# Where a norm's factor is made: from GpSimd's power to ScalarE's Ln and Exp, in 40 norms of a four-layer Mamba stage

## The chip, the core and the metric

The kernel is one launch on one core of a Trainium2 chip. The metric is the device time of that launch in microseconds (us); the kernel before took 1812.58 us, the median of three runs (1812.49 to 1823.68). The engines are named as in the profile: PE is TensorE, PEld its weight load, DVE VectorE, ACT ScalarE, POOL GpSimd, SP SyncE (which only issues transfers here).

## The reference, cut to what matters

Eight sequences of 256 positions by 128 features pass through eight blocks, each added to its input after a norm without weights. The third block is a Mamba stack of four layers, and each layer starts with a norm of its own:

```python
def _layernorm(x, axis=-1, eps=1e-05):
    m = jnp.mean(x, axis=axis, keepdims=True)
    v = jnp.var(x, axis=axis, keepdims=True)
    return (x - m) / jnp.sqrt(v + eps)
...
for layer in range(4):                      # of _L1_attn_ref, on _layernorm(x)
    hn = layer_norm(h, ln_w, ln_b)          # (h - mu) * rsqrt(var + 1e-5) * w + b
    h = h + mamba_block(hn, ...)
...
# inside mamba_block, for each position t
h = exp(dt_t * A) * h + dt_t * B_t * u_t    # a scan along the sequence
y = sum over states of h * C_t
```

The other blocks are a spiking attention and an FP4 feed-forward ahead of the Mamba stack, and behind it a gated feed-forward, linear attention, a mixture of eight experts, a convolution-like layer and a product-key layer.

## The kernel before, in words

Work is cut into sequences: a tile is one sequence as 2 x 128 rows. Five lines of work run side by side on the same engines, and each engine has one fixed order in which it takes turns between them, written out as a string of letters with counts in the table `ORDER`: `u` is setup, `f` the Mamba front, `s` the Mamba scan, `a` and `b` two lines that carry all other blocks, for four sequences each. One letter takes one step of that line, up to the next `yield` in its function. Engines wait for each other by semaphores only, and each engine carries out its instructions strictly in this order, so an instruction that waits holds back all that stands behind it on its engine.

The Mamba stack is worked off in 32 units (8 sequences x 4 layers), two sequences in turn, so that unit k+2 continues what unit k computed. A unit is a front and a scan.

- **Front** (class `Front`): the output of unit k-2 is gated (L840), projected and added (L843); the norm; a transpose (L378, read by ACT at L383); four projections with what ACT makes of each (L915, L920, L923, L928 to L935); `dt` (L860, DVE); `dt*u` (L895, POOL). SP then spreads rows of `dt` and `dt*u` over the partitions (L1003) and B and C by way of DRAM (L870, L878).
- **Scan** (class `Scan`): eight groups. For each, ACT makes four exponentials (L1027), DVE a product into PSUM (L1044) and the scan (L1052), POOL multiplies by C (L1062) and PE adds up the states (L1081).

A norm takes these steps: `bn_stats` and `bn_aggr` on DVE (L353, L356) give mean and variance; `norm_pool` on POOL makes four small products of 128 x 2 numbers: variance plus epsilon (L362), minus the mean (L363), the power -0.5 (L365), their product (L367); `norm_act` on ACT applies the factor and the offset to the tile (L372). There are 104 norms. 40 belong to the front: one for each unit, and one more (prefix `"h"`) where a sequence enters the stack. These write the memory tile `m`; the 64 norms of the other lines write `o`. ACT's function tables come in sets that are loaded by an instruction of their own (L345, in the helper `table`), where the set held is not the one wanted; Identity and Relu need no certain set here.

Of the kernel before, what the change touches and what calls it, by code (L numbers as in the profile page):

```python
# [10 lines left out]
ALU = mybir.AluOpType  # L11
# [185 lines left out]
class Stage:  # L197
# [6 lines left out]
    def pe(self, e, n, *a):  # L204
# [5 lines left out]
        "uf3s8f3s8f3s8f2sfs7f3s8f3s8f3s8f3s8f3sas2a2s5a4f2a2sb2afsabs6b3f3sbs7b4a6f3as3asas4fa2f2s3asas2absa2sb5f3bs7b4sf"  # L210
        "b2fb2s4bs4fs2f2sfs5f2s2fs6f2afs8ba3f3a2s5a3s3a3f2s3b3s2fs3bf3b2sbs5b4a2s2fa5sf2as3as4a4b3abfa2bfs7bsb2fb8s2f3s6f"
        "a3s2as2fsa2fsa4sasasfs3f2s2b2s2b2ab2f3sbsbs4b3s2ba7f3s8a2f3as8a2b5af3as7b3sb3ab3f3s2bs4bs5f3s5a12b12a14b3a2b14a",
    "pe":
        "a23u2abab13ab2abab6a2baba3bfbfbf2afasb3aba5ba3bafa2faf3sbab3a3b2sab2fab3abafb2sfsf3sbfb2fab2abfabf3bs2ba6sbfa6bf"
        "a2fbfafsfasa3ba4sab2fba4fsbsf2bfafsfa2sfbf2bf2bsb8sb2sfb6fasfbfbf2sb2fa3f3s2f2asfsbaba3baf2a3b2fbaf2bsa4b2asfabab"
        "a2fsfabfa2fbfbasa3ba3ba3sbafab2afbabfasa3fbafbasfab2a2ba3babsabfb3a2bfbafsbfbfsbabfababsabfbasa4ba2bfa2b2afbabafa"
        "fa2fsb3ab4ab5sbfabababsafafsfaf2ab5sb4fb2a2b3f2a4f2bfas2aba3b2absfa2b4a8faf2bfbfs2a2b3aba2ba2sa4baba2fb3fafb2faf"
        "s2b2ab3fb5sba2bfabab3fab2fb2a2sbfabfsfba4sfba2ba3f2bf2sfabsb3a4b3sfaba2fbfafafbafasa2saba3b2abasabafb2afbafa2fbaf"
        "absfb2a2bababsa2ba2b2abab3a2bsbfa2ba2ba2bfa2fababfsfabfsbab2aba3ba2bsbab2fb2ab2fb3fab2f2abafa2b3asab5sa2b8sfa4ba"
        "f2bf2sfa4babsba2b2a2babsa2fa3baba3f2b4afafsa2faba2sa3b2a3bab2a2sabfa2b2afafb2sfafafa2bsab4sbfbasaba2bafsfa2fbfbf"  # L220
# [24 lines left out]
    "pool":
        "ua3b2u9ab2af2a2f2b2sfs2bs2fs5fs2as4f2s5fs2absa2s2fs3fs5fsbs5af2b2s5fs6fs5f3s2bs6faf2s5fbs3afsas4fs5fsasbs2fs2bsf"
# [8 lines left out]
def program(nc, ap):  # L255
    with ExitStack() as ctx:
# [575 lines left out]
        class Front(Stage):  # L832
# [49 lines left out]
            def pool(self, e, n, k):  # L882
# [1061 lines left out]
```

## Time and profile before

| What | us |
|---|---|
| median of three runs | 1812.58 |
| lowest, highest | 1812.49, 1823.68 |
| profiled execution, first to last instruction (span) | 1807.1 |
| median less that span | 5.5 |
| DVE busy, of the span | 1436.8 (80%) |
| PE busy | 1480.0 (82%) |
| ACT busy | 1338.4 (74%) |
| POOL busy | 1210.7 (67%) |

For the profiled execution no time but its span is given; what lies around the span in a run is taken as the difference to the median, 5.5 us. The profile is of one execution. Its rows give busy time of an engine, the mean duration of an instruction in ns, and the idle time of the engine ahead of it with the engine that ended it. Three stretches differ: up to 110 us no scan runs; from 110 to 1576 us the 32 units' scans run; after that only the last two sequences go through the remaining blocks.

### The profile page before, as it was taken

How to read it: one execution, taken by the hardware profiler on the slowest of the kernel's cores; microseconds unless marked ns; L12 is line 12 of the kernel's file. 1: busy time of each engine (PE TensorE's matmuls, PEld its weight loads, DVE VectorE, ACT ScalarE, POOL GpSimd, SP SyncE). 2: the span in 40 equal slices, each digit the busy share in tenths (PEclk: the TensorE clock that was granted, in tenths of full speed). 3: DMA queues.
4: the chain of work that ended last, by engine and by line, in shares of the span. 5: the costliest groups of instructions: out<-in, count | busy, mean ns of one | idle time of the engine just before them, and what ended most of it. 6: DMA issues, size and time to landing. Idle time of an engine off the chain costs nothing.

```text
span 1807.1 us, 27511 instructions
## 1 busy us (share of the span) xinstructions
PE 1480.0 (82%) x9545; PEld 1061.4 (59%) x9545; DVE 1436.8 (80%) x2200; ACT 1338.4 (74%) x2742; POOL 1210.7 (67%) x999
## 2 busy tenths in 40 slices
PE   5677677667899996676879999689899977899975
PEld 2343333345677775444557777566677755677854
DVE  4679999999988899889998778887998998611154
ACT  4468657757998887786788878798998887744453
POOL 4148659876777688886667667887778978800055
PEclk9678768778999998687999999899999988899987
DMA  5023412523443542221444543242544513122200
GB/s 198 1 71 72 117 39 82 117 71 107 128 135 95 173 117 58 71 71 39 117 119 127 147 121 93 59 137 72 162 106 136 158 47 92 47 83 74 99 1 6
DMA packets 84585, 170.10 MB, mean 94 GB/s; under 512 B 9440, under 2 KB 14944, under 8 KB 84064
## 3 DMA queue, kind: packets, MB, share of 16 engines
q1 hardware_dynamic: 84448, 168.36, 33.4%
q8 instruction: 76, 1.25, 0.3%
q14 instruction: 61, 0.50, 0.1%
HBM read 99.11 MB, written 2.10 MB: 56 GB/s over the span
## 4 chain that ended last, share of the span: by engine, by line
PE 46%; DVE 21%; ACT 17%; POOL 8%; issue 5%; DMA 2%; SPq 0%; DVEq 0%; POOLq 0%; ACTq 0%
DVE m L1052 9%; ACT m L1027 5%; PE ps L1444 5%; PE ps L966 5%; PE ps L1456 5%; DVE dtuB L1044 4%; ACT L345 4%; PE ps L1081 3%; PE ps L1183 3%; PE ps L1315 3%; POOL o L1670 2%; POOL o L1665 2%; PE ps L713 2%; ACT o L670 2%; PE ps L700 2%
## 5 line engine op out<-in xcount | busy, mean ns | idle before, releaser
L1062 POOL TENSOR_TENSOR m<-m 128x1024 f32<-128x1024 f32 x256 | 768.9, 3008 | 84.8 <-DVE m L1052 84.4
L1052 DVE TENSOR_TENSOR_SCAN m<-m,dtuB 128x1024 f32<-128x1024 f32 x256 | 584.9, 2285 | 18.6 <-ACT m L1027 5.6
L1027 ACT ACTIVATE m<-m,Aneg 128x255 f32<-128x255 f32 x1024 | 427.6, 497 | 24.5 <-DMA m<-m 23.2
L1044 DVE TENSOR_TENSOR dtuB<-m 128x1024 f32<-128x1024 f32 x256 | 342.5, 1338 | 13.1 <-DMA m<-m 5.0
L345 ACT ACT_TABLE_LOAD x188 | 241.2, 1283 | 3.3
L362 POOL TENSOR_TENSOR o<-o,mhalf 128x2 f32<-128x2 f32 x64 | 19.7, 308 | 222.1 <-DVE o L356 222.1
L1081 PE MATMUL ps<-m,w_const 128*32 128x256 f32 x2048 | 148.7, 415 | 5.7 <-POOL m L1062 5.7
L1425 ACT ACTIVATE o<-ps,w_mo 128x256 f32<-128x256 f32 x256 | 106.2, 471 | 51.0 <-PE ps L1448 50.9
L1444 PE MATMUL ps<-o 128*128 128x256 f32 x512 | 138.2, 392 | 6.8 <-ACT o L1425 5.2
L966 PE MATMUL ps<-m,wc 128*128 128x256 f32 x512 | 136.2, 425 | 6.2 <-ACT m L383 6.2
L1456 PEld LDWEIGHTS ps<-o 128*128 128x128 f32 x1024 | 128.6, 191 | 16.3 <-issue 4.9
L1456 PE MATMUL ps<-o 128*128 128x128 f32 x1024 | 136.4, 277 | 0.4 <-DMA o<-in_mox 0.3
L1768 PE MATMUL ps<-w_const,o 128*128 128x128 f32 x512 | 90.0, 340 | 55.8 <-DVE o L1636 36.1
L1183 PE MATMUL ps<-o 128*128 128x256 f32 x512 | 121.9, 385 | 10.4 <-issue 5.1
L966 PEld LDWEIGHTS ps<-m,wc 128*128 128x128 f32 x512 | 108.3, 216 | 30.6 <-ACT m L383 10.0
L1768 PEld LDWEIGHTS ps<-w_const,o 128*128 128x128 f32 x512 | 81.7, 245 | 67.6 <-ACT o L1707 45.4
L670 ACT ACTIVATE o<-ps 128x512 f32<-128x512 f32 x112 | 66.3, 593 | 68.2 <-PE ps L713 42.4
L713 PE MATMUL ps<-o 32*128 32x256 bf16 x224 | 55.9, 344 | 74.1 <-ACT o L670 60.9
L1183 PEld LDWEIGHTS ps<-o 128*128 128x128 f32 x512 | 93.2, 190 | 31.5 <-issue 14.8
L1081 PEld LDWEIGHTS ps<-m,w_const 128*32 128x32 f32 x2048 | 70.0, 118 | 70.3 <-issue 26.1
L1444 PEld LDWEIGHTS ps<-o 128*128 128x128 f32 x512 | 88.4, 190 | 26.7 <-ACT o L1425 12.6
L1670 POOL TENSOR_TENSOR o<-o 128x512 f32<-128x512 f32 x64 | 89.2, 1394 | 21.5 <-DVE o L1630 20.4
(246 smaller groups left out, 2783.8 us busy)
## 6 DMA issues: line engine op xcount, KB each, us to landing
m<-m SPq DMA_DIRECT2D x256, 256.0 KB, 4.9
m<-spread SPq DMA_DIRECT2D x64, 512.0 KB, 5.0
o<-in_mox SPq DMA_DIRECT2D x128, 256.0 KB, 3.4
o<-in_l1x SPq DMA_DIRECT2D x88, 256.0 KB, 2.9
w_mb<-in_mb SPq DMA_DIRECT2D x1, 2288.0 KB, 12.1
m<-in_cwr SPq DMA_DIRECT2D x1, 2048.0 KB, 16.0
w_l3f<-in_l3f SPq DMA_DIRECT2D x1, 1536.0 KB, 17.4
X<-in_x SPq DMA_DIRECT2D x4, 256.0 KB, 7.2
```

The source lines that it names most:

```text
L345: e.preload_act_table_set(SETS[kind])
L966: op = e.matmul(b[:, h * CH:h * CH + CH], wc[:, l, j, h * 128:h * 128 + 128], v.xT[:, j:j + CH], start=j == 0, stop=j == 3)
L1027: op = e.activation(dA[at % NA][:, j, 1:CH], R[q][:, h * CH + 1:h * CH + CH], ACT.Exp, scale=Aneg[:, l, 4 * g + j:4 * g + j + 1])
L1044: e.tensor_tensor(dtuB[:, :, :], bc(R[q][:, (2 + h) * CH:(3 + h) * CH].unsqueeze(1), 4, CH), Br[k % 2], ALU.mult).then_inc(S.dve, n.tick(f ...
L1052: e.tensor_tensor_scan(flat(G[at % NG]), flat(dA[at % NA]), flat(dtuB[:, :, :]), 0.0, ALU.mult, ALU.add).then_inc(S.dve, n.tick(f"s{g}"))
L1062: e.tensor_tensor(G[at % NG], G[at % NG], Cr[k % 2], ALU.mult).then_inc(S.pool, n.tick(f"c{g}"))
L1081: op = e.matmul(S.y[32 * q:32 * q + 32, h * CH:h * CH + CH], red, G[(8 * k + g) % NG][:, j, :], start=False, stop=j == 3, skip_group_check ...
L1183: op = e.matmul(b[:, 0:CH], v.ring[(at + j) % RING][:, cut(k)], src[:, k, :], start=k == 0, stop=k == 3)
L1444: e.matmul(b[:, j * CH:j * CH + CH], v.ring[p // 2 * 2 % MRING][:, cut(p % 2 * 2 + j)], v.xT, start=j == 0, stop=False, skip_group_check=True)
L1456: op = e.matmul(a[:, cut(i)], v.hd[p % 2][:, j, cut(i)], v.ring[(p // 2 * 2 + 1) % MRING][:, cut(p % 2 * 2 + j)], start=False, stop=p == 1 ...
L1670: e.tensor_tensor(v.Em[h % 2], v.Em[h % 2], v.md, ALU.mult).then_inc(T.pool, n.tick(f"w{i}{h}"))
L1768: op = e.matmul(a[:, cut(k)], v.Em[h % 2][:, cut(k)], ident, start=h == 0 and k == 0, stop=h == 3, skip_group_check=True)
```

## The change

For the 40 norms of the front, ACT makes the factor: Ln of the variance with epsilon as the bias, then Exp of -0.5 times that. Both functions are in one table set, the one which the scan's exponentials use; ahead of Ln the helper `table` loads it if another is held. GpSimd keeps two products: minus the mean, and, once ACT's Exp is done, that times the factor. The 64 other norms stay as they were. The table `ORDER` is new on all five engines.

```diff
 ORDER = {
-        "a23u2abab13ab2abab6a2baba3bfbfbf2afasb3aba5ba3bafa2faf3sbab3a3b2sab2fab3abafb2sfsf3sbfb2fab2abfabf3bs2ba6sbfa6bf"
+        "a23u2a2b16a3b7a3b2a3b2f2bf3a2bsb3a2ba7bfa3f2a2f2sb6a5sb2fasb2ab3f2sf3sfb5fbafasbafsf2b2a4ba2sfa2ba4baf2bf3s2aba2"
...
+        def front_rs(e, n, T, v, p=""):
+            table(e, "exp")
+            e.wait_ge(T.dve, n.dve(f"{p}mv1"))
+            e.activation(v.ve, v.mv[:, :, 1], ACT.Ln, bias=mhalf[:, 2:3]).then_inc(T.act, n.tick(f"{p}ve"))
+            e.wait_ge(T.act, n.act(f"{p}ve"))
+            e.activation(v.rs, v.ve, ACT.Exp, scale=-0.5).then_inc(T.act, n.tick(f"{p}rs"))
+            yield
+
+        def front_nb(e, n, T, v, p=""):
+            e.wait_ge(T.dve, n.dve(f"{p}mv1"))
+            e.tensor_tensor(v.nb, v.mv[:, :, 0], mhalf[:, 4:6], ALU.mult).then_inc(T.pool, n.tick(f"{p}ng"))
+            e.wait_ge(T.pool, n.pool(f"{p}ng"))
+            e.wait_ge(T.act, n.act(f"{p}rs"))
             e.tensor_tensor(v.nb, v.nb, v.rs, ALU.mult).then_inc(T.pool, n.tick(f"{p}nb"))
...
@@ class Front, pool @@
                 if l == 0:
-                    norm_pool(e, n, F, v, "h")
+                    front_nb(e, n, F, v, "h")
                     yield
-                norm_pool(e, n, F, v)
+                front_nb(e, n, F, v)
                 yield
@@ class Front, act @@
                 if k == 0:
                     e.wait_ge(loaded["mb"], 16)
                     e.wait_ge(U.pe, U.at(0, "pe", "w2"))
+                    e.wait_ge(U.pool, U.at(0, "pool", "mhalf"))
                 if l == 0:
+                    yield from front_rs(e, n, F, v, "h")
                     norm_act(e, n, F, v, X2(UNITS[k][0]), v.hs, "h")
                     yield
+                yield from front_rs(e, n, F, v)
                 norm_act(e, n, F, v, v.hs, v.xn)
```

In the changed kernel lines stand elsewhere: Ln is L371 and Exp L373, minus the mean L378, the offset L381, the norm's application L386, a table load L344, the scan's exponentials L1044, POOL's multiply by C L1079 and `dt*u` L909.

The first place is POOL at the norm of unit 28, whose four products `m` stood behind the scan multiplies (L1062) of unit 26 and `dt*u` (L895) of unit 27. Before:

```order
L1062 TENSOR_TENSOR m<-m 128x1024 x3
L895 TENSOR_TENSOR m<-m 128x512
L362 TENSOR_TENSOR m<-m,mhalf 128x2
L363 TENSOR_TENSOR m<-m,mhalf 128x2
L365 TENSOR_TENSOR m<-m,mhalf 128x2
L367 TENSOR_TENSOR m<-m 128x2
L425 COPY o_vz<-o 128x2x4x8 x4
L1062 TENSOR_TENSOR m<-m 128x1024 x5
L895 TENSOR_TENSOR m<-m 128x512
L1062 TENSOR_TENSOR m<-m 128x1024 x4
```

The same place in the changed kernel:

```order
L1079 TENSOR_TENSOR m<-m 128x1024 x5
L909 TENSOR_TENSOR m<-m 128x512
L378 TENSOR_TENSOR m<-m,mhalf 128x2
L381 TENSOR_TENSOR m<-m 128x2
L439 COPY o_vz<-o 128x2x4x8 x4
L1079 TENSOR_TENSOR m<-m 128x1024 x4
L909 TENSOR_TENSOR m<-m 128x512
L1079 TENSOR_TENSOR m<-m 128x1024 x5
```

Two of the four products are gone, and the next `dt*u` stands behind four scan multiplies where it stood behind five. The same move by one multiply is found at 14 of the 32 `dt*u`, and the opposite one at one.

The second place is ACT at the same norm of unit 28, between exponentials of the scan (L1027, then L1044) and work of the linear attention (L1269, then L1286). Before:

```order
L1027 ACTIVATE m<-m,Aneg 128x255 x4
L1269 ACTIVATE o<-ps 128x512
L372 ACTIVATE m<-m 128x128 x2
L1425 ACTIVATE o<-ps,w_mo 128x256 x2
L1027 ACTIVATE m<-m,Aneg 128x255 x4
```

And in the changed kernel:

```order
L1044 ACTIVATE m<-m,Aneg 128x255 x4
L371 ACTIVATE m<-m,mhalf 128x2
L373 ACTIVATE m<-m 128x2
L386 ACTIVATE m<-m 128x128 x2
L1286 ACTIVATE o<-ps 128x512
L397 ACTIVATE m<-ps,w_mb 128x256
```

Ln, Exp and the application now follow each other directly, with nothing between Exp and the application that would cover POOL's product. At 15 of the 40 norms nothing stands there; at the others some work of other lines does.

The third place is ACT at the entering norm of unit 25, between a gelu line (L1152, then L1169) and the product-key layer's silu (L1707, then L1724). Before:

```order
L345 ACT_TABLE_LOAD
L1152 ACTIVATE o<-ps,w_l1f 128x256 x2
L345 ACT_TABLE_LOAD
L1707 ACTIVATE o<-o 128x512 x2
L372 ACTIVATE m<-X,m 128x128 x2
L1715 ACTIVATE o<-o 128x256
L345 ACT_TABLE_LOAD
```

And in the changed kernel:

```order
L344 ACT_TABLE_LOAD
L1169 ACTIVATE o<-ps,w_l1f 128x256 x2
L344 ACT_TABLE_LOAD
L371 ACTIVATE m<-m,mhalf 128x2
L373 ACTIVATE m<-m 128x2
L344 ACT_TABLE_LOAD
L1724 ACTIVATE o<-o 128x512
L386 ACTIVATE m<-X,m 128x128 x2
```

A load of the exp set now stands directly ahead of Ln, and another behind Exp, where the norm needed none. A load stands directly ahead of Ln at 10 of the 40 norms; the whole program has 202 loads at that line where it had 188. The work that DVE does ahead of the end of each unit's scans is, instruction for instruction, the same at 25 of the 32 units and differs at the others by a few small ones.

## Rows read from the trace of the kernel before

**Rows 1.** The page: the span, and busy time of each engine.

```profile
span 1807.1 us, 27511 instructions
PE 1480.0 (82%) x9545; PEld 1061.4 (59%) x9545; DVE 1436.8 (80%) x2200; ACT 1338.4 (74%) x2742; POOL 1210.7 (67%) x999
```

**Rows 2.** Busy time by stretch: us, then PE, PEld, DVE, ACT, POOL, clock, DMA.

```profile
395.00:750.00 355.00, 304.13 (x2024) 230.47 (x2024) 319.75 (x421) 294.00 (x623) 276.69 (x204) 0.92 0.42 117
...
1140.00:1340.00 200.00, 169.06 (x1112) 129.20 (x1113) 174.23 (x284) 175.99 (x345) 155.37 (x134) 0.96 0.35 98
...
110.00:1576.00 1466.00, 1211.37 (x7991) 866.08 (x7990) 1309.86 (x1793) 1178.69 (x2424) 1114.67 (x827) 0.90 0.37 101
```

**Rows 3.** The chain that ended last, by engine, from the page.

```profile
PE 46%; DVE 21%; ACT 17%; POOL 8%; issue 5%; DMA 2%; SPq 0%; DVEq 0%; POOLq 0%; ACTq 0%
```

**Rows 4.** DVE's waits, 110 to 1576 us: total, times, longest.

```profile
DVE m L860 <- ACT ps L935: 8.7, 7, 3.4
...
DVE dtuB L1044 <- DMA m<-m: 5.0, 5, 1.8
...
DVE dtuB L1044 <- DMA m<-spread: 1.4, 1, 1.4
```

**Rows 5.** Groups of instructions: POOL's four products of the front's norms.

```profile
L365 POOL TENSOR_TENSOR m<-m,mhalf 128x2 f32<-128x2 f32 x40 | 29.7, 743 | 0.0
...
L367 POOL TENSOR_TENSOR m<-m 128x2 f32<-128x2 f32 x40 | 15.4, 386 | 3.1
...
L362 POOL TENSOR_TENSOR m<-m,mhalf 128x2 f32<-128x2 f32 x40 | 13.1, 329 | 81.4 <-DVE m L356 81.4
...
L363 POOL TENSOR_TENSOR m<-m,mhalf 128x2 f32<-128x2 f32 x40 | 8.8, 221 | 0.0
```

**Rows 6.** Timeline of POOL at a norm of unit 21: start, us, instruction.

```profile
997.82 0.20 POOL L362 TENSOR_TENSOR m<-m,mhalf 128x2 f32<-128x2 f32 x1
...
998.89 0.19 POOL L367 TENSOR_TENSOR m<-m 128x2 f32<-128x2 f32 x1
```

**Rows 7.** Timeline at the norm of unit 28, all engines.

```profile
1339.25 0.30 DVE L356 BATCH_NORM_AGGREGATE m<-m 128x2 f32<-128x6 f32 x2
...
1339.63 0.19 POOL L362 TENSOR_TENSOR m<-m,mhalf 128x2 f32<-128x2 f32 x1 [3.38 <-DVE m L356]
...
1339.93 0.69 POOL L365 TENSOR_TENSOR m<-m,mhalf 128x2 f32<-128x2 f32 x1
1340.45 1.23 DVE L1044 TENSOR_TENSOR dtuB<-m 128x1024 f32<-128x1024 f32 x1 [0.90 <-DMA m<-m]
1340.70 1.04 POOL L367 TENSOR_TENSOR m<-m 128x2 f32<-128x2 f32 x1
...
1341.77 0.88 ACT L372 ACTIVATE m<-m 128x128 f32<-128x128 f32 x2
```

**Rows 8.** Single lines: ACT's smallest function calls, ns min/median/max.

```profile
L579 ACT ACTIVATE asg<-w_l3a x1: 203/203/203, 37.8 to 37.8; 128x1 f32<-128x1 f32 x1
...
L1698 ACT ACTIVATE o<-o x16: 256/256/262, 676.2 to 1783.7; 128x64 f32<-128x64 f32 x16
```

**Rows 9.** Groups of instructions: ACT's table loads.

```profile
L345 ACT ACT_TABLE_LOAD x188 | 241.2, 1283 | 3.3
```

**Rows 10.** Timeline of ACT around one table load.

```profile
1205.31 0.84 ACT L1152 ACTIVATE o<-ps,w_l1f 128x256 f32<-128x256 f32 x2
1206.16 1.28 ACT L345 ACT_TABLE_LOAD   x1
1207.46 1.33 ACT L1707 ACTIVATE o<-o 128x512 f32<-128x512 f32 x2
```

**Rows 11.** ACT's waits over the span: the front's norms for POOL.

```profile
ACT m L372 <- POOL m L367: 13.0, 18, 2.0
```

More of the change, by code:

```diff
@@ L209 @@
     "sp":
[L210 to L212 removed]
+        "uf3s8f3s8f3s8fsf2s7f3s9f2s7f2s2f2s6f2s8f2sfa3s3fs4a6f3asb2s2as5b4f2bs8fb4a5fsf2s7a4f3sa3s5b2asab2a2sbf2b3s6b2s2f2"
@@ L216 @@
[L216 to L220, printed above, removed]
@@ new lines @@
+        "f2bsbasb2ab2a5sb3abfb3ab2fsb2fbfa2fb2fab3a4bsb5a2b7sfa5bsf2bf3a4basb2a3b2a2b2safa4b2a3safb2fb2fa2fafabsa6b2a4b3a2"
+        "sfa2sab3afb2af3a2fb2a3sb4sa2fab3a4f2s2fbfbfab2a2sfab3fa2bfb2fsf2b2a4b2sba4b3sbafa2b2sf2b2fb2fa2fabsa2b10sfb5sfb2f"
+        "sfaf2bab5absbsafb6f2a2fba4fasfba2ba5bsfbsb3aba5b2a5b4asa2ba5b2ab2asa2faba3bab2a2b2a3ba3bababa2b3a2b2a5b2a2b2a2ba"
+        "b2abab3a2b3ab3ababa2baba5babab3ab2a2bab2a2b2ab5ab7ab12a2ba2ba3b5a2b2a5b4a2b3a3b5",
+    "dve":
+        "a8u3ba2b7au2aua7b3a2fb2fba7b5fbfbs5fs3b2sb4sbfs9as2fs3f2a2s8fa2f3as9as2a4bfs4b2a2s3ba2bfba5sf2s8bs2b4fs8fsfbfs2ab"
+        "s8a2b2f2a3f2b5s10fs10fas2af2s3as7bfafabf2s2fsbs6as7fab2f3bs2aba2fs2ab4s7fb2s7ba2fsbf2a3s4babs5fs7fs4fafs2a2b2as3b"
+        "sbs2fbsbsfs2f2s13f2bf2b2s4bs8a2s3a2fsas2asfaf2s13fa6fa3s3fafba2bs10a4b2a5fbs3a3sb2s3a2bfbf2a3fa4bsbs2b2sb3s4bsfb2"
+        "s5b2fb2sb5sas2ba2f2b2sa2fab2s4b7as2as3fa3fs2f2asas8ba2sb2s2afs2ab3fsf2s4bs6bsb3sa2fb2s4fa2babfafs2b2s7fs7as2fa2f2"
+        "sb2as5b4sfs11fsf2s6b4sfs3a2s3fa2f2as2a2s8a2fa7sas3a2sf2sb2fsfb2a9bs3ab2asfas3a2s4asa2b2ab3fbf2b3s6bfbsa2sbs5b6a4f"
+        "b2sb4s3b2s2f3s2asb2sa2s2bsbafs10f3s5b2s7f2b3fbfs10fs9fsbf2sb2s2bs4fs8fs2f2s10fa2safasaf2s3a2b2s8ba3bsa5bababfa2s3"
+        "a6fa3fsb2ab4a2sb2s2a2s2bs3ba2ba2bsbs3b8s2a2b3safa2fab6a4b10a7b3ab2a2b2a7b4abab4a4ba2b2a4bab5ab6ab",
@@ new lines @@
+    "act":
+        "a11ua5ba4u3ab4ab10a3b5aba2bfafafafb2f2bf3abab2a2bsf2as2asabafsfbfa4f4bsbs2ab2sa4s3b3s2ab3f3basf2sf2sbsfbfb2fs2ba2"
+        "sfabf3sba3s3a2basa2sa2sbaf3s2b2f4a3bs2aba3bs4a5fsfsb2safsbf4asaf3sbs2f2asfbfs2bsb2sb3s2bs2b2absfb3f2bs2fbf3bfsfa2"
+        "safs4fsfsbf4asfabsba2fbafafs2fsafa2b3faf2s3a2bsa2b3s2a2sfa3fa2fafb2fs2afsfab2asa2s2ab2asasasb2fafb2fsasafabfab3a"
+        "f2b2sab2a3s2b2sbfbfsafbs2fbfsbsaf2ab3saf2asabfbasas2bsbfabf2asfa2b2sab2sbsabs2ba2sa2f2bfs2af3asfbab2sbabasba2fs2b"
+        "fsbfs2a3f2abf2sa2ba3s2babs2b2a3fbfbsfba2fa2sa4sfb3f4a2b2sbasbsasba4babsas2b2abfbf4bfb2a3s2bfbf2b6s2a2b2asbfbabf2a"
+        "b3s4bfa3bfsf2aba3s2bsaba2sf3s2bfa2f3b3sba2bsa3s3b2a2baf3abfafsafs2afas2ab2asab2as2ab2fab2f2asbfafab2fbasb3afabsab"
+        "s2bab2s2ba2bs2basf2abafsbas2fabf2b2fab3a2s3abasbabf2bfabsfabafsfabfa3babsbabasb2sba3safafb2s2f3asbf3a2bfa3sbas2ba"
+        "b2a2ba2babs3a2ba2fbfa4fsbf2b2s2bsfbafa2faba2fa3sab2a2b2ababs3a2bfasbfbabfs2f2b2a2f2b2a2s2b2s4b2afb2sasaf2s2fabf2"
+        "b3fa2b4sf2bfs3bfafbfsbfbas2bas2ba2b2s4bf3sb2faf2abfabsbsb3sbs4bfab2f2s2f2bf2sb2abasasbaf2b2sfs2asafab2a2fas2abf2a"
+        "ba3b2a4bs2b2a2b2a4s3ab2a5b3abs2a2baba2ba2bsb2a2b2a7b2a2b2aba2b2a3b2ab3a2b2a2bab3ab3a2b3ab2ab4ababa2babab3a2bab3ab"
+        "ab2ab3ab4a3b2ababa2b4a3b2aba3b2ab3a2bab2a3b6",
@@ L250 @@
+        "s5afs3a3s2fs6fa9sabfs3bs2a4fa3ba3bs3asf2a2b2sb4s2b4fs4b6sb3abf2bs2b2s3fs2fas5fbs4fs2afbs4fsas3fs4afs2b2s2fs5fs2b"
+        "s2fs3a2fa2s6fa9s2asbfsfba5ba4sabs2afs3b5fsb5fsas4ab4fb6s2bfas4fs5fs2bs5f2bs4fs5fbs4fs4fs5fas2a2fsabs4bsa4ba5bafs2"
+        "a10b3sab7s5b9abs2ba2b3a4b4a10b9a3ba7b10",
 }
```

36 lines of the change are left out of this document (9 added, 27 removed).

## The prediction

> **What bounds the kernel now.** I read the page's busy times first, then the busy times by stretch, the chain that ended last, DVE's waits, and at last the norm itself in the timeline. No engine fills the span: PE is busy for 82% of it, DVE for 80%, ACT for 74%, POOL for 67% [rows 1]. The stretches tell more. From 110 to 1576 us, where the scans run, DVE is busy for 1309.86 of 1466 us, 89%, and ACT for 1178.69 us, 80% [rows 2]. So the middle is held by DVE, with 156 us of idle time in it, and every other engine has some slack; the last 231 us hold none of the front's norms. There are exceptions inside the middle: from 1140 to 1340 us ACT is the busiest engine with 175.99 of 200 us, just ahead of DVE's 174.23 [rows 2]. The chain that ended last fits a kernel without one bound: PE 46%, DVE 21%, ACT 17%, POOL 8% [rows 3]. These shares say what a microsecond more or less on an engine has been worth here on average, which is far less than a microsecond.
>
> How much does DVE wait for the front, of which the norm is a part? Its product `dt` waited 8.7 us in 7 places for the last step of ACT, and the scan's first product 5.0 us in 5 places for the spread rows, and 1.4 us in one for B [rows 4]. That makes 13 places and 15.1 us. In the other units the scans of the other sequence, and work of the lines a and b, cover the front. This is the ceiling for what a shorter norm can give directly.
>
> **The change part by part.** *The norm's way from variance to factor.* Where nothing disturbs POOL its four products take 1.26 us: the first starts at 997.82, the last starts at 998.89 and takes 0.19 [rows 6]. Their mean durations are 329, 221, 743 and 386 ns, 1.68 us in all [rows 5]; the difference is mostly DVE in the way. The timeline shows one such case: the last product begins at 1340.70 and takes 1.04 us instead of 0.19, and it ends just as DVE's product, which had begun at 1340.45 and took 1.23, does [rows 7]. The new way is Ln, Exp, and one product on POOL, the other being done beside Ln. No row shows Ln or Exp of 128x2. The nearest are a sigmoid of 128x1 with 203 ns and an Exp of 128x64 with 256 ns [rows 8]; these are my bounds, and I take 230 ns for each. The product remains exposed to DVE: 190 ns undisturbed [rows 6], 386 on average [rows 5]. The hand-over from POOL to ACT costs 0.03 us (1340.70 + 1.04 to 1341.77), that from DVE to POOL 0.08 (1339.55 to 1339.63) [rows 7]; the new way has one crossing more, for which I take 0.05. Undisturbed this gives 2 x 0.23 + 0.05 + 0.19 = 0.70 us against 1.26, on average 2 x 0.23 + 0.05 + 0.39 = 0.90 against 1.68: a saving of 0.56 to 0.78 us a norm, and I take 0.6. At 10 of the 40 norms a table load of 1283 ns [rows 9] now stands directly ahead of Ln; where ACT doesn't reach it before the variance is ready, it eats the saving twice over, so I count these ten as nothing. What pays is where DVE waits for the front: 13 places x 0.6 us x 30/40 = 5.9 us gained. Bounds: none, if what is late next is the C multiply or the transfer, and all 15.1 us of these waits.
>
> *ACT's added work.* 80 calls of 230 ns are 18.4 us, and 14 more table loads of 1283 ns are 18.0 us: 36.4 us. In the middle ACT has 1466 - 1178.69 = 287 us of idle time to hide that in, but its order is fixed and its idle time lies in small pieces. By ACT's share of the chain, 17% [rows 3], 36.4 us cost 6.2 us. Bounds: nothing, if all fits into idle time, and the full 36.4 us, where PE and DVE wait right behind. What ACT stands still for at the norm changes little: before, it waited 13.0 us in 18 places for POOL's last product [rows 11]; now it waits at up to 15 norms for about 0.05 + 0.39 + 0.03 us, 7 us at most.
>
> For table loads the trace shows this: one of 1.28 us starts 0.01 us after the ACTIVATE ahead of it ended, and the next ACTIVATE begins 0.02 us behind it, at 1207.46 [rows 10]. The Trainium skill has a rule that speaks against this change: "ScalarE: Activation LUTs", section "What ACT_TABLE_LOAD costs", puts every switch to another set at about 2.66 us, 1283 ns of load and some 1380 ns of drain. By that the 14 loads would cost 37 us instead of 18, ACT's bill would be 55.6 us, and the sum would come out 3.3 us later, still no change that can be measured. The trace agrees with the load and shows no drain, so the sum goes by the row.
>
> *POOL's work taken away.* 40 additions and 40 powers: 13.1 + 29.7 us [rows 5], 42.8 us. By POOL's share of the chain, 8% [rows 3], that gives back 3.4 us. Part of it is illusory: POOL carries out its queue in order, so its last product now waits for ACT's Exp, and behind it stand scan multiplies and `dt*u`. If ACT comes late, POOL stands still for it as long as it used to calculate. Bounds: 0 and, with POOL in the way of everything, 42.8 us.
>
> *The new order.* It moves no work between stages: DVE's instructions ahead of the end of a unit's scans are the same set at 25 of 32 units, so the last scan and the tail behind it have the same work before them as they had. What moves are single steps by about one scan group. The one move with a direction is `dt*u`, one scan multiply earlier in POOL's queue at 14 units; what it can shorten is the 5.0 us that DVE waited for spread rows [rows 4], counted above already. I take the order as zero, and bound it by the waits of DVE for the front, 15 us either way.
>
> **The sum.** -5.9 + 6.2 - 3.4 = -3.1 us on the profiled span of 1807.1 us [rows 1], 1804.0 us. The span lies 5.5 us under the median of the runs shown; with these, 1809.5 us. A change of over 1% of this kernel is over 18 us, which is about what its measurement can tell from no change; I forecast one that it can't tell.
>
> **The rivals.** *The front's latency was on the path everywhere (faster).* Each sequence's unit follows its own last one, and two sequences alternate; if the recurrence and not DVE sets the pace, all 40 norms pay. At the upper saving of 0.78 us this gives 31 us, less ACT's 6.2: 1812.6 - 25 = about 1788 us. For it speaks that POOL's and ACT's parts of the norm do appear among the waits [rows 7, 11]; against it that DVE is 89% busy in the middle and waits for the front for only 15.1 us in all [rows 2, 4]. Chance 0.14.
>
> *ACT pays in full (slower).* From 395 to 750 us ACT has 61 us idle of 355 [rows 2], in pieces, and the order places about half of the added calls and loads between the ends of units 7 and 15, roughly this stretch. In its fixed order every load pushes back the copies and exponentials behind it, for which PE waits, and POOL waits in the queue for Exp. The point from which it decides is where the added time on ACT exceeds the idle pieces between two hand-overs, as it does at once from 1140 to 1340 us, where ACT is the busiest engine already [rows 2]. Its price is 36.4 us less the 5.9 that the front saves: 1812.6 + 30.5 = about 1843 us. Against it speaks that only 17% of the chain ran over ACT [rows 3]. Chance 0.13.
>
> *POOL isn't relieved, because it now waits where it calculated.* Then the 3.4 us are missing, and the front gains less, perhaps half: -3 + 6.2 gives 1816 us, no change to a measurement. Chance 0.20.
>
> **How the numbers follow.** My forecast has 0.53, POOL's rival 0.20; both lie within 1%, together 0.73. Faster by over 1% has 0.14 and slower by over 1% 0.13. The likeliest time is 1809.5 us. The range is to leave out the farther half of each rival. The lower end: all of DVE's waits for the front and POOL's share gone, 1812.6 - 15.1 - 3.4 = 1794.1, and from there two thirds of the way to the first rival's 1788, 1790 us. The upper end: half of ACT's bill with nothing gained by the front, 1812.6 + 18.2 = 1830.8, and a little of the way from there to 1843, 1833 us.
>
> **What would show it.** Right: Ln and Exp at 200 to 260 ns each; POOL some 43 us less busy, ACT some 36 us more, DVE unchanged; from the variance to the application of the norm about 0.6 us less than before; the last scan's end and the tail each within some 10 us of before. The first step is wrong if the scans begin earlier in unit after unit, and the gain exceeds 15 us; the second if idle time of PE or DVE that ends with ACT grows by more than about 10 us; the third if POOL's idle time that ends with ACT's Exp is as large as the 43 us that it saved. The whole is wrong if the units' scans drift by more than a group, 3.6 us, at places where no norm stands: then it is the order that decides.

## The result, and the profile after

The changed kernel takes 2040.82 us, the median of four runs (2032.24 to 2049.84); the kernel before took 1814.73 us beside it (1812.49 to 1823.68). The ratio is 1.1241, with a 95% interval of 1.1207 to 1.1275: 226 us slower. The forecast was 1809.5 us, its range ended at 1833, and neither held.

The page of the changed kernel, its span and busy times, answers to [rows 1], and its chain by engine to [rows 3]:

```profile
span 2047.8 us, 27569 instructions
...
PE 1594.0 (78%) x9545; PEld 1127.5 (55%) x9545; DVE 1462.5 (71%) x2200; ACT 1378.3 (67%) x2836; POOL 1151.2 (56%) x919
...
PE 53%; ACT 24%; DVE 8%; POOL 6%; issue 4%; DMA 2%; SPq 2%; DVEq 0%; POOLq 0%; ACTq 0%
```

The engines that the change touches moved as was foreseen: ACT is busy for 39.9 us more than in [rows 1] (36.4 forecast), POOL for 59.5 us less (42.8 forecast). DVE, which was to stay as it was, is busy for 25.7 us more, 20.6 of them in the scan's products. None of these makes 226 us. PE has the same 9545 instructions, yet is busy for 114 us more. Every engine's share of the span fell, so much of the time lies in waits, and the chain moved from DVE (21% to 8%) to PE and ACT.

Where was it lost? Busy times by stretch of the changed kernel (us, then PE, PEld, DVE, ACT, POOL, clock, DMA); the first is the 32 units' scans, [rows 2]'s last row, the second the tail:

```profile
110.00:1812.00 1702.00, 1324.78 (x8017) 929.13 (x8018) 1342.04 (x1803) 1221.88 (x2525) 1060.32 (x757) 0.83 0.32 88
1812.00:2047.00 235.00, 197.03 (x1209) 161.16 (x1208) 63.21 (x240) 107.85 (x216) 65.85 (x98) 0.90 0.16 50
```

The tail takes 235 us where it took 231 (1576 to 1807). The stretch of the scans takes 1702 us instead of 1466 for nearly the same work. The last scan of units 0, 15 and 31 in DVE's timeline (start, us, instruction), in the kernel before:

```profile
145.75 2.29 DVE L1052 TENSOR_TENSOR_SCAN m<-m,dtuB 128x1024 f32<-128x1024 f32 x1
...
790.16 2.29 DVE L1052 TENSOR_TENSOR_SCAN m<-m,dtuB 128x1024 f32<-128x1024 f32 x1 [1.48 <-issue]
...
1573.74 2.27 DVE L1052 TENSOR_TENSOR_SCAN m<-m,dtuB 128x1024 f32<-128x1024 f32 x1
```

and in the changed kernel:

```profile
167.81 2.29 DVE L1069 TENSOR_TENSOR_SCAN m<-m,dtuB 128x1024 f32<-128x1024 f32 x1
...
905.50 2.29 DVE L1069 TENSOR_TENSOR_SCAN m<-m,dtuB 128x1024 f32<-128x1024 f32 x1
...
1809.54 2.29 DVE L1069 TENSOR_TENSOR_SCAN m<-m,dtuB 128x1024 f32<-128x1024 f32 x1
```

The delay is 22 us at the end of unit 0, 115 at unit 15 and 236 at unit 31: some 7 us a unit (1.4 to 17), with no unit in which it shrinks, and at unit 0 already more than the 15 us by which the prediction bounded the whole order. The groups of the norm in the changed kernel show what it costs by itself (times, busy us, mean ns | idle ahead, what ended it), against [rows 5, 8, 9]:

```profile
L344 ACT ACT_TABLE_LOAD x202 | 259.2, 1283 | 3.6
L371 ACT ACTIVATE m<-m,mhalf 128x2 f32<-128x2 f32 x40 | 11.7, 291 | 17.6 <-DVE m L355 17.5
L373 ACT ACTIVATE m<-m 128x2 f32<-128x2 f32 x40 | 8.1, 203 | 1.3
...
L378 POOL TENSOR_TENSOR m<-m,mhalf 128x2 f32<-128x2 f32 x40 | 18.2, 454 | 121.2 <-DVE m L355 121.2
L381 POOL TENSOR_TENSOR m<-m 128x2 f32<-128x2 f32 x40 | 10.5, 262 | 52.6 <-ACT m L373 51.6
```

And DVE's waits over the span (total, times, longest), against [rows 4]:

```profile
DVE m L1069 <- ACT m L1044: 38.8, 21, 8.6
DVE m L874 <- ACT ps L952: 36.2, 19, 5.4
```

The front's `dt` (L874) now waits 36.2 us in 19 places for ACT's last step, where it waited 9.0 in 8 over the whole span (8.7 in 7 of them in the stretch of [rows 4]). The scan itself waits 38.8 us for its exponentials, where it waited 5.6. These are two of many pairs that grew. So I had two suspects: the new order, and the norm on ACT.

### The profile page after: what moved, and what is told of

Read it like the earlier page. It is cut to its first block, busy times and chain, and to the rows that moved or that the text cites. A ratio compares the mean times of both kernels' runs of the same rounds, so it can differ in the third digit from the quotient of the medians.

```text
span 2047.8 us, 27569 instructions
## 1 busy us (share of the span) xinstructions
PE 1594.0 (78%) x9545; PEld 1127.5 (55%) x9545; DVE 1462.5 (71%) x2200; ACT 1378.3 (67%) x2836; POOL 1151.2 (56%) x919
## 4 chain that ended last, share of the span: by engine, by line
PE 53%; ACT 24%; DVE 8%; POOL 6%; issue 4%; DMA 2%; SPq 2%; DVEq 0%; POOLq 0%; ACTq 0%
ACT m L1044 6%; PE ps L983 5%; ACT L344 5%; PE ps L1461 4%; PE ps L1098 4%; PE ps L1785 4%; PE ps L1200 4%; PE ps L1332 3%; PE ps L1473 3%; PE ps L714 2%; DVE m L1069 2%; ACT o L684 2%; POOL m L1079 2%; PE ps L727 2%; PE ps L1343 2%
## 5 line engine op out<-in xcount | busy, mean ns | idle before, releaser
L1079 POOL TENSOR_TENSOR m<-m 128x1024 f32<-128x1024 f32 x256 | 752.5, 2949 | 149.1 <-DVE m L1069 135.9
L1069 DVE TENSOR_TENSOR_SCAN m<-m,dtuB 128x1024 f32<-128x1024 f32 x256 | 584.8, 2285 | 70.5 <-ACT m L1044 38.8
L1044 ACT ACTIVATE m<-m,Aneg 128x255 f32<-128x255 f32 x1024 | 426.5, 497 | 26.4 <-DMA m<-m 13.8
L1061 DVE TENSOR_TENSOR dtuB<-m 128x1024 f32<-128x1024 f32 x256 | 363.1, 1418 | 15.4 <-DMA m<-m 8.1
L344 ACT ACT_TABLE_LOAD x202 | 259.2, 1283 | 3.6
L1098 PE MATMUL ps<-m,w_const 128*32 128x256 f32 x2048 | 154.6, 431 | 10.2 <-POOL m L1079 10.0
L983 PE MATMUL ps<-m,wc 128*128 128x256 f32 x512 | 144.6, 444 | 15.1 <-ACT m L397 15.1
L1461 PE MATMUL ps<-o 128*128 128x256 f32 x512 | 142.7, 402 | 13.4 <-ACT o L1442 10.7
L1200 PE MATMUL ps<-o 128*128 128x256 f32 x512 | 135.2, 419 | 20.0 <-DMA o<-in_l1x 10.4
L1785 PE MATMUL ps<-w_const,o 128*128 128x128 f32 x512 | 100.4, 373 | 60.4 <-DVE o L1653 40.9
L1473 PEld LDWEIGHTS ps<-o 128*128 128x128 f32 x1024 | 134.5, 197 | 18.7 <-issue 6.2
L1473 PE MATMUL ps<-o 128*128 128x128 f32 x1024 | 141.5, 283 | 0.3
L983 PEld LDWEIGHTS ps<-m,wc 128*128 128x128 f32 x512 | 113.8, 228 | 42.0 <-ACT m L397 19.7
L1785 PEld LDWEIGHTS ps<-w_const,o 128*128 128x128 f32 x512 | 93.5, 278 | 68.3 <-ACT o L1724 51.7
L1200 PEld LDWEIGHTS ps<-o 128*128 128x128 f32 x512 | 103.9, 210 | 44.7 <-issue 13.6
L727 PE MATMUL ps<-o 32*128 32x256 bf16 x224 | 59.5, 359 | 86.7 <-ACT o L684 73.4
L1461 PEld LDWEIGHTS ps<-o 128*128 128x128 f32 x512 | 90.5, 195 | 34.2 <-ACT o L1442 20.0
```

The costliest lines, as they stand in the source:

```text
L344: e.preload_act_table_set(SETS[kind])
L983: op = e.matmul(b[:, h * CH:h * CH + CH], wc[:, l, j, h * 128:h * 128 + 128], v.xT[:, j:j + CH], start=j == 0, stop=j == 3)
L1044: op = e.activation(dA[at % NA][:, j, 1:CH], R[q][:, h * CH + 1:h * CH + CH], ACT.Exp, scale=Aneg[:, l, 4 * g + j:4 * g + j + 1])
L1061: e.tensor_tensor(dtuB[:, :, :], bc(R[q][:, (2 + h) * CH:(3 + h) * CH].unsqueeze(1), 4, CH), Br[k % 2], ALU.mult).then_inc(S.dve, n.tick(f ...
L1069: e.tensor_tensor_scan(flat(G[at % NG]), flat(dA[at % NA]), flat(dtuB[:, :, :]), 0.0, ALU.mult, ALU.add).then_inc(S.dve, n.tick(f"s{g}"))
L1079: e.tensor_tensor(G[at % NG], G[at % NG], Cr[k % 2], ALU.mult).then_inc(S.pool, n.tick(f"c{g}"))
```

## The experiments

Each run was timed beside the kernel before on the same chip; differences in us are between these medians.

**The order and the norm, apart.** The first kernel keeps the changed kernel's `ORDER` and computes the norm as before; ACT's step for Ln and Exp is left empty:

```diff
         def front_rs(e, n, T, v, p=""):
-            table(e, "exp")
-            e.wait_ge(T.dve, n.dve(f"{p}mv1"))
-            e.activation(v.ve, v.mv[:, :, 1], ACT.Ln, bias=mhalf[:, 2:3]).then_inc(T.act, n.tick(f"{p}ve"))
-            e.wait_ge(T.act, n.act(f"{p}ve"))
-            e.activation(v.rs, v.ve, ACT.Exp, scale=-0.5).then_inc(T.act, n.tick(f"{p}rs"))
             yield
...
-                front_nb(e, n, F, v)
+                norm_pool(e, n, F, v)
```

> The changed kernel's order of work on all engines, with the norm of before: GpSimd makes epsilon and power again, and ScalarE's step for Ln and Exp stays in the order as an empty one (so the result is the same, by the old way). Theory A, the new order itself costs the time: about 2000 to 2060 us, as the changed kernel's 2041, and each unit of the scan again some 5 to 8 us longer than before. Theory B, Ln and Exp on ScalarE cost it (ScalarE stands at Ln for the variance, and GpSimd for Exp): the time falls back to 1800 to 1840 us. If each has a part, something between, and the part can be read off.

Measured: 2023.87 us, ratio 1.1164 (1.1096 to 1.1233), 207 us more than before, as theory A had it. The last scans of units 0, 15 and 31 in this kernel:

```profile
169.88 2.29 DVE L1063 TENSOR_TENSOR_SCAN m<-m,dtuB 128x1024 f32<-128x1024 f32 x1
...
891.51 2.29 DVE L1063 TENSOR_TENSOR_SCAN m<-m,dtuB 128x1024 f32<-128x1024 f32 x1
...
1782.15 2.29 DVE L1063 TENSOR_TENSOR_SCAN m<-m,dtuB 128x1024 f32<-128x1024 f32 x1
```

They are 24, 101 and 208 us late against the kernel before: the same drift from unit to unit, with a norm that is the same as there.

The second keeps the order of before and takes the new norm, its 40 steps on ACT put in as `f` where the trace of before has the variance ready:

```diff
         def norm_dve(e, n, T, v, src, p=""):
...
+        def front_rs(e, n, T, v, p=""):
+            table(e, "exp")
...
-                norm_pool(e, n, F, v)
+                front_nb(e, n, F, v)
...
+                yield from front_rs(e, n, F, v)
                 norm_act(e, n, F, v, v.hs, v.xn)
```

> The order of before on all engines, with the changed kernel's norm: Ln and Exp are put into ScalarE's order of before at the place where, in the trace of before, the variance was ready; nothing else moves. Theory A, the new order costs the time: within some 20 us of before, 1800 to 1835 us. Theory B, Ln and Exp on ScalarE cost it: well over 1900 us, up to the changed kernel's 2041.

Measured: 1840.02 us, ratio 1.0137 (1.0088 to 1.0186), 5 us above theory A's range and far from B's. The order makes 207 of the 226 us; the norm makes 23 in the old order. In the new one it is some 19 (226 less 207), hardly clear of noise, since the intervals of the two ratios overlap. In the old order, too, the new norm costs time rather than gaining it. The waits of that kernel (total, times, longest) show where ACT now waits for the variance and POOL for the factor:

```profile
ACT m L372 <- DVE m L356: 11.3, 9, 5.0
...
POOL m L382 <- ACT m L374: 26.2, 27, 2.3
```

And DVE's waits for the front in it, the three of [rows 4]:

```profile
DVE m L875 <- ACT ps L953: 9.7, 12, 3.4
...
DVE dtuB L1062 <- DMA m<-m: 5.7, 6, 2.2
...
DVE dtuB L1062 <- DMA m<-spread: 1.5, 1, 1.5
```

They come to 16.9 us over the span, where the kernel before has 15.4 over its own: no gain from a shorter norm. The norm's way isn't shorter, either. From the end of the variance (L356) to the start of the norm's application it takes 138.6 us over the 40 norms in this trace and 116.7 in that of before, 0.55 us more a norm. Only the shortest way fell, from 1.37 to 1.06 us.

**The norm's bill.** The kernel before, with only the table loads that the second kernel needs (206 instead of 188), ahead of the same 40 places:

```diff
+        def front_rs(e, n, T, v, p=""):
+            table(e, "exp")
+            yield
```

> The order and the norm of before; only the loads of the exp table set are added where the run with the old order and the new norm had them (18 more than before), without Ln and Exp, and GpSimd makes the factor as before. If the loads are what ScalarE's new task costs, 1835 to 1842 us, like that run's 1840; if it is the small calls and the waits for variance and Exp, 1815 to 1822 us; by their share of the chain (17%) 1821 us.

Measured: 1828.25 us, ratio 1.0070 (1.0042 to 1.0098). This lies between the ranges that were set for loads and for calls and waits. 18 loads of 1283 ns are 23.1 us of ACT's time, of which 12.2 reach the end (7.6 to 17.8 by the interval); 10.9 of the 23 us are left for the calls and the waits, 1 to 21 with the noise of both runs. The prediction counted 17%; the loads alone pay about 53%. Most of what they take stands in the norm's way: from variance to application the 40 norms need 134.7 us in this trace, 18.0 more than before, though the norm is the old one.

**Which part of the order?** From here on the kernel is that of before, norm included, and only `ORDER` differs. First the turns of one or several engines were put as the changed kernel has them. Some pairs had to stay where another engine's old order needs them: of 807 pairs of PE's turns that stand the other way round 75 stayed, of ACT's 767 92, of DVE's 454 13. One piece of each table, of PE, ACT, DVE and POOL:

```diff
-        a9u2abab13ab2abab6a2baba3b
+        a9u2a2b16a3b7a3b2a3b
...
-        a17bua3u3ab6ab6ab2a2b4
+        a11ua5ba4u3ab4ab10a3b4
...
-        a6u3ba3b7uaua2ua5b3a2fbfb2a7
+        a6u3ba2b7au2aua7b3a2fb2fba7
...
-        ua3b2u9ab2af2a2f2b2sfs2bs2fs5fs2as4
+        ua3b2u4au4b2auf3ba2f2s2b2s2fs7fas5
```

PE's turns:

> The kernel before with PE's turns alone moved to the new order: by exchanges of neighbouring turns as far as the waits of the other engines allow (of 807 pairs of turns that stand the other way round in the two orders, 75 stay as before). The norm is the old one. Theory C, the loss comes from PE and ACT taking longer runs of turns of one line, so that each hand-over between them is waited for: a large part of the loss, 1900 to 2010 us. Theory D, it comes from the order of scans, of GpSimd and of the transfers: 1810 to 1840 us.

ACT's turns:

> The kernel before with ACT's turns alone moved to the new order in the same way (of 767 pairs 92 stay as before). Theory C: a large part of the loss, 1900 to 2010 us. Theory D: 1810 to 1840 us.

Those of DVE, POOL and SP:

> The kernel before with the new turns of DVE (13 of 454 pairs as before), GpSimd and SyncE (all), while PE and ACT keep theirs. Theory C: 1810 to 1850 us. Theory D: most of the loss, 1950 to 2024 us.

Those of PE and ACT together:

> The kernel before with the new turns of PE and ACT together (8 of 1574 pairs as before), while DVE, GpSimd and SyncE keep theirs. Theory C: most of the loss, 1960 to 2024 us; if it is less than the sum of the losses with PE alone and ACT alone, the mismatch between engines was a part of those. Theory D: 1810 to 1850 us.

Those of POOL and SP:

> The kernel before with the new turns of GpSimd (118 pairs the other way round) and SyncE (556 pairs), while PE, DVE and ACT keep theirs. If transfers or GpSimd's multiplies, standing elsewhere, are what cost 196 us together with DVE's turns: over 1900 us. If it is DVE's turns: 1810 to 1850 us. Theory E: 1840 to 1900 us.

| Turns of the changed kernel on | us | ratio (95%) | more than before, us |
|---|---|---|---|
| PE | 2112.20 | 1.1616 (1.1580 to 1.1652) | 295 |
| ACT | 2131.02 | 1.1720 (1.1603 to 1.1836) | 314 |
| PE and ACT | 2087.30 | 1.1479 (1.1435 to 1.1523) | 270 |
| DVE, POOL, SP | 2013.76 | 1.1075 (1.1008 to 1.1141) | 196 |
| POOL, SP | 1933.98 | 1.0648 (1.0604 to 1.0692) | 118 |
| all five | 2023.87 | 1.1164 (1.1096 to 1.1233) | 207 |

No engine is the culprit: every part costs, 118 to 314 us where the whole costs 207, PE or ACT alone more than the whole, and the parts don't add up. PE, ACT and the two together lie above all ranges that I had set for them. My two ideas, that long runs of one line on PE and ACT do the harm, or that it is done by DVE's, POOL's and SP's order with the transfers, fall as sole causes. What the table does fit is that each engine's order suits the others', and the durations, and that a mismatch is paid for; this is argued from the sums, not shown.

**Is it this order, or any other one?** In the next kernel all turns of line `a` on PE, DVE, ACT and POOL are placed as if that line ran 2 us earlier (803 pairs); in the one after it 271 pairs of neighbouring turns, picked at random, are exchanged (81 on PE, 77 on ACT, 56 on SP, 45 on DVE, 12 on POOL), a tenth of the 2702 pairs that the change turns. A piece of PE's table of the one, and of ACT's of the other:

```diff
-        a11u2abab13ab2abab6a2baba2
+        a11ua2ub13a2b3ab7a4b2a
...
-        ab5a2babafafafb2fbf2afbab2a2safabas2abs2fabaf
+        ab5a2baba2f2afb2fbf2afbab2a2safabas2abs2fabfa
```

> The kernel before, its norm unchanged; on PE, DVE, ACT and GpSimd all turns of line a are put where they would stand if that line ran 2 us earlier against the others than it does in the trace of before (803 pairs of turns stand the other way round, against 2146 in the new order on these engines). The four engines are thus moved together, as one plan. Theory E, the order of before fits the real durations and any other order of about its kind costs, whichever it is: 1870 to 2000 us. Theory G, the new order has a fault of its own: 1805 to 1840 us.

Measured: 2046.78 us, ratio 1.1269 (1.1227 to 1.1312), 231 us more.

> The kernel before with neighbouring turns of different lines exchanged at random places, a tenth as many on each engine as separate the new order from the old (81 on PE, 45 on DVE, 77 on ACT, 12 on GpSimd, 56 on SyncE). Theory E: a cost for each exchange, 1840 to 1900 us. Theory G: under 1830 us.

Measured: 2042.13 us, ratio 1.1244 (1.1195 to 1.1293), 226 us more, 0.83 us for each exchange. Both lie above the ranges of theory E (2000 and 1900 us at most), which had the direction right and the size too small. So other orders cost as much as the new one, which needs no fault of its own to explain it; it is the order of before that does better than all that were tried. Nor does the number of pairs set the price: 271 at random cost as much as the change's 2702, of which each comes to 0.08 us. (These two also brought 33 and 17 further table loads, at most 42 and 22 us of ACT's time.)

**One exchange after the other, or all lost with the first?** Every tenth and every third of the same exchanges:

> The kernel before with every tenth of the 271 random exchanges of neighbouring turns: 27 of them (8 on PE, 8 on ACT, 6 on SP, 4 on DVE, 1 on POOL), table loads unchanged at 188. All 271 cost 226 us, 0.83 us each. If each exchange costs by itself (theory E1): 27 x 0.83 = 23 us, 1835 to 1845 us. If a few disturbances already bring the loss and more add little (theory E2, a schedule that tips over): 1880 us or more. If small numbers disappear in the slack of the engines (E3): within 9 us of before.

> The kernel before with every third of the 271 random exchanges: 90 (27 on PE, 25 on ACT, 19 on SP, 15 on DVE, 4 on POOL); they bring 7 further table loads. E1, each by itself: 90 x 0.83 = 75 us, 1880 to 1900 us. E2, tipping over: 1960 us or more. E3: under 1850 us.

| Exchanges | us | ratio (95%) | more, us | per exchange, us |
|---|---|---|---|---|
| 27 | 1836.12 | 1.0119 (1.0098 to 1.0141) | 21.6 | 0.80 |
| 90 | 1909.10 | 1.0529 (1.0503 to 1.0554) | 94.6 | 1.05 |
| 271 | 2042.13 | 1.1244 (1.1195 to 1.1293) | 226.1 | 0.83 |

In this one draw each exchange costs by itself, to within a third: the 27 lie in theory E1's range, the 90 are 9 us above it (they also brought 7 table loads, at most 9 us). One of the 27 shows how. On DVE the front's addition (L843) and a scan change places:

```diff
-        s2fs10fsf2as2
+        s2fs10f2sfas2
```

DVE's timeline there, in the kernel before (start, us, instruction [idle ahead <- what ended it]):

```profile
522.61 0.68 DVE L840 TENSOR_TENSOR m<-ps,m 128x512 f32<-128x512 f32 x1
523.21 2.28 DVE L1052 TENSOR_TENSOR_SCAN m<-m,dtuB 128x1024 f32<-128x1024 f32 x1
526.29 0.42 DVE L843 TENSOR_TENSOR m<-ps,m 128x256 f32<-128x256 f32 x1 [0.80 <-PE ps L949]
...
528.29 1.23 DVE L1044 TENSOR_TENSOR dtuB<-m 128x1024 f32<-128x1024 f32 x1
```

and in the kernel with 27 exchanges, where all lines are one less:

```profile
527.67 0.68 DVE L839 TENSOR_TENSOR m<-ps,m 128x512 f32<-128x512 f32 x1
531.34 0.42 DVE L842 TENSOR_TENSOR m<-ps,m 128x256 f32<-128x256 f32 x1 [2.99 <-PE ps L948]
531.80 2.29 DVE L1051 TENSOR_TENSOR_SCAN m<-m,dtuB 128x1024 f32<-128x1024 f32 x1
...
535.53 1.22 DVE L1043 TENSOR_TENSOR dtuB<-m 128x1024 f32<-128x1024 f32 x1
```

In both the addition begins 3.0 us after the gated output (L840) has ended, when PE has projected it (L949). Before, the scan runs in that time, and the addition then waits 0.80 us. With the two exchanged, DVE stands 2.99 us for PE, and the scan behind it then begins without a wait of its own. The gated output (L840) starts 5.06 us later than before (527.67 against 522.61), the scan 8.59 us later (531.80 against 523.21): one exchanged pair, 3.5 us, of which 2.2 are left at the next product (535.53 against 528.29, 7.24 us late). The unit's last scan ends 8.9 us late, that of the unit before it 5.1. An instruction that stands one place early holds its engine, and what stands behind it is late for all who wait for that. In this one place the rows show it; for the hundreds of pairs of the change it is argued from there and from the sums above.

**Can an order that fits be had?** If the loss is a misfit, an order fitted to the durations should give it back with the new norm. Six kernels tried that: neighbouring turns were exchanged as long as a replay of all turns with their waits and measured durations ended sooner. Pieces of PE's table, of the first and of the fourth kernel, both against the changed kernel:

```diff
-        a14u2a2b16a3b7a3b
+        a12uauab2a2b11ab2a2b8a2ba
...
-        a9u2a2b16a3b7a3b2a3b
+        a9u2abab10ab3a2b9a2baba3b
```

> The changed kernel with all five orders refitted: starting from its own orders, neighbouring turns (one to four places) were exchanged as long as a replay of the turns with their waits, at the durations read from the traces (PE's from the kernel before, the others from the changed kernel), ended sooner; by that replay, an estimate, the end comes some 200 us before that of the orders it started from. Nothing that is computed changes. Theory E (the loss is only that the new orders don't fit what the turns take on the chip, and an order that fits gives it back): 1780 to 1860 us, granted clock back to 0.88 or more. Rival H (orders found from one execution's durations are, on the chip, as bad as any other order that is not the one of before): 1930 to 2060 us, clock 0.84 to 0.87. Rival N (the norm on ACT needs the time whatever the order): not under 2000 us.

> The kernel before, with its own norm, its five orders refitted in the same way from its own durations (the replay's end moves some 50 us earlier, an estimate). Theory E: 1760 to 1820 us. Rival H: the refitted order is one more order that is not that of before, with more exchanged pairs (PE 1038, ACT 1169, DVE 674, SP 609, POOL 178) than the changed kernel's against before's, so 1930 to 2060 us. Beside the refitted order with the new norm it also tells what the norm costs once each has an order that fits: by the two kernels in the order of before about 23 us.

> The new norm, refitted in the same way but starting from the order of before with the 40 turns put in (which took 1840.0 us). Theory E: 1770 to 1840 us, and near the refit that started from the changed kernel's own orders, so that where one starts does not matter. Rival H: 1930 to 2060 us.

Measured: 2095.15 (1.1574, 1.1507 to 1.1641), 2071.45 (1.1419, 1.1400 to 1.1438) and 2116.01 us (1.1673, 1.1631 to 1.1716). All three are slower than the changed kernel, and above the ranges of both theories. The first one's table loads (times, busy us, mean ns) say where part of it is:

```profile
L348 ACT ACT_TABLE_LOAD x318 | 408.0, 1283 | 5.7
```

318 loads instead of 202 are 149 us of ACT's time; the other two have 307 instead of 188 and 320 instead of 206. The replay had not charged a load for a change of table set. The second attempt charges it, and the other things that these traces had taught:

> The changed kernel with its five orders refitted again, starting from its own. This time the replay of the turns at the traces' durations also charges 1.28 us for every table load that an order brings (the order now has 205 loads, the changed kernel 202, the first refit 318), lets POOL's and DVE's products exclude each other as the traces show it, slows PE's work where the traces show the lower granted clock, and takes the mean over varied durations. Pairs that stand the other way round than in the changed kernel's order: PE 937, ACT 925, SP 590, DVE 577, POOL 178. By that replay, an estimate, the end moves some 130 us earlier than in the order it started from. Theory E (a misfit, to be had back by an order that fits): 1830 to 1930 us, granted clock 0.87 or more. Rival H (every order but that of before costs it): 1980 to 2110 us, clock 0.84 to 0.86.

> The new norm, refitted in the same second way from the order of before with the 40 turns put in (1840.0 us; 206 loads, now 197). Pairs turned against that order: PE 751, ACT 792, SP 644, DVE 438, POOL 148, about as many as between the changed kernel's order and that of before. The replay's end moves some 40 us earlier, an estimate. Theory E: 1790 to 1860 us. Rival H: 1950 to 2110 us.

> The kernel before, refitted in the same second way. The replay finds next to nothing to gain (8 us, an estimate; 188 loads, now 187), yet 774 pairs on PE, 734 on ACT, 596 on SP, 445 on DVE and 127 on POOL stand the other way round, nearly the changed kernel's numbers (807, 767, 556, 454, 118). Theory E: it is which pairs are exchanged, not how many, that costs: 1800 to 1850 us. Rival H: 1950 to 2110 us.

Measured: 2024.94 (1.1160, 1.1121 to 1.1200), 2012.30 (1.1097, 1.1055 to 1.1140) and 2001.06 us (1.1015, 1.0976 to 1.1054). All lie in rival H's ranges; the theory that a fit gives the loss back expected 1930 us at most, and fell for orders found in this way. The last kernel gives a reason to doubt the tool: it is the kernel before, with an order that the replay held for 8 us better. Its waits for C on POOL and for B on DVE, both of which come by way of DRAM (total, times, longest), the latter against [rows 4]'s 1.4:

```profile
POOL m L1063 <- DMA m<-spread: 52.0, 10, 9.8
...
DVE dtuB L1045 <- DMA m<-spread: 35.9, 8, 9.0
```

and its page:

```profile
PE 1563.7 (78%) x9545; PEld 1113.8 (56%) x9545; DVE 1510.0 (75%) x2200; ACT 1336.5 (67%) x2741; POOL 1203.0 (60%) x999
```

B and C landed after their first users were ready. Over the six refitted kernels these two waits come to 49 to 88 us together, in the kernel before to 1.4. And DVE's 2200 instructions were 73 us longer than in [rows 1], since more of them met POOL's (below): 124 took over 0.1 us longer than the median of their kind in the kernel before, 129.5 us in all, where that kernel has 79 such with 55.0, and all of these began while POOL was at work. That the replay misjudges these two things, and that they make its orders slow, is argued; no run tests it. So no order that I tried keeps what the order of before has, and none with the new norm is as fast as the old order with 40 turns put in, 1840.0 us. Whether such an order exists stays open, and there is no version that beats the kernel before.

## Why the prediction was wrong, step by step

- **The new order: the step that failed.** It read "I take the order as zero, and bound it by the waits of DVE for the front, 15 us either way". The order costs 207 us by itself, with the norm of before. The error was in what was looked at: that no work moves between stages, and that a step moves by about one scan group, says nothing of what stands behind the moved step. The bound covered DVE's waits for the front alone, while 2702 pairs of turns on five engines had changed places. The prediction's own last test was a drift of the units by more than 3.6 us at places where no norm stands. The kernel with the new order and the old norm comes nearest to it, and drifts by 24 us at unit 0 and 208 at unit 31. How an order costs is shown at one exchanged pair; for the whole table that stays open.
- **ACT's added work: right in size, too cheap.** ACT's busy time rose by 39.9 us against 36.4 forecast; Ln takes 291 ns and Exp 203 where I had taken 230 for each. The price by ACT's share of the chain was wrong: 17% was assumed, and 18 loads alone pay about 53%. A chain's share averages over work that may stand anywhere; these loads stand ahead of the front's steps. In the old order the norm made ACT 38.2 us busier and costs 23 us, some 60%. That 1840.0 us is near the 1843 of the rival "ACT pays in full" is luck: the rival takes off a gain of 5.9 us that isn't there.
- **The rule on table loads.** The row stood: 202 loads at 1283 ns with 3.6 us of idle time ahead of them all, each at most 0.02 us behind the instruction ahead of it, and 165 of them with the next one within 0.05 us behind. So no drain shows here either. By the 2.66 us of the Trainium skill ("ScalarE: Activation LUTs", section "What ACT_TABLE_LOAD costs") the 18 loads would take 48 us of ACT, an estimate from its figure; the rows have 23.1, of which 12.2 reach the end.
- **POOL's relief: its price stays open.** In the old order POOL's busy time fell by 40.2 us (42.8 forecast), and its last product waited 26.2 us for Exp. In the changed kernel that wait is 51.6 us, more than the 43 us saved, which is the condition named for this step's failure; but there all is late. No run takes POOL's work away alone, so neither the 3.4 us nor its rival is shown.
- **The norm's way: longer, not shorter.** The two calls take 0.49 us together against 0.46 forecast, Ln alone above the 200 to 260 ns that were named. But from variance to application a norm takes 0.55 us more in the old order, where 0.6 less was taken, and DVE's waits for the front grew by 1.5 us instead of shrinking by 5.9. The step put the loads at nothing for the norms where they stand; with the loads alone the way is 0.45 us longer a norm. The rival by which the front's latency counts everywhere, 1788 us, asks for the same saving and falls with it.

## What to carry to other kernels

Where every engine has one fixed order, the table of turns is part of the kernel's speed: a change that comes with a new table is first a change of order. Its price can't be read from the work that moved, nor from how many pairs changed places: here it was 0.8 to 1.05 us for a random neighbouring pair and 0.08 for a pair of the new table. Put the new steps into the old order, time that, and only then reorder. A chain's share is a poor price for work added at one certain place; add that work alone, as the loads were here, and measure.

## What the runs showed of the hardware

**PE was slower where waits were longer.** PE's busy time rose by 114 us for the same instructions, and the mean granted clock fell from 0.897 to 0.836. Busy time times clock is nearly the same: 1480.0 x 0.897 = 1328 us before, 1594.0 x 0.836 = 1333 after, 1573.8 x 0.853 = 1342 with the 271 exchanges, and 1315 to 1357 over all runs. So here more waits went with a slower PE, more of the time at the lower of its two levels (1.2 instead of 2.4 GHz). Waits alone can cost: with the 27 exchanges the clock was 0.896, as before, and 21.6 us were lost. How much of the 207 us is waits and how much is this clock, and whether the clock brings waits of its own, no run here separates.

**Products on DVE and POOL shut each other out.** DVE's product `dtuB` takes 1.23 us where nothing is in its way. Its mean is 1338 ns in the kernel before and 1585 ns in that kernel with its first refitted order. Its group there, and then one case in the timeline:

```profile
L1046 DVE TENSOR_TENSOR dtuB<-m 128x1024 f32<-128x1024 f32 x256 | 405.8, 1585 | 56.8 <-DMA m<-spread 29.8 <-DMA m<-m 20.5 <-issue 2.1
```

```profile
158.91 4.66 POOL L1064 TENSOR_TENSOR m<-m 128x1024 f32<-128x1024 f32 x2
...
161.78 2.88 DVE L1046 TENSOR_TENSOR dtuB<-m 128x1024 f32<-128x1024 f32 x1 [1.14 <-DMA m<-spread]
164.69 2.29 DVE L1054 TENSOR_TENSOR_SCAN m<-m,dtuB 128x1024 f32<-128x1024 f32 x1
```

POOL's second product ends at 163.57; DVE's, begun while it ran, ends at 164.66, 1.09 us later, nearly its whole length. In this trace 79 of the 256 products took over 1.4 us; each of them began while POOL was at work, and ended 1.09 to 1.10 us after POOL's instruction did. The kernel before has 32 such, 31 of them with POOL at work. The other way round there is the case of [rows 7], where POOL's small product ends with DVE's. The scan (L1054) shows no such stretching: its mean is 2283 to 2285 ns in every run. So an order also decides which of these instructions meet, and the trace shows that as a longer instruction, not as a wait.
